# Softplus sum on one engine, a projection split between prefix sums, and a choice number written by ScalarE, in a linear-attention and mixture-of-experts kernel

### Which function is being tuned?

```python
q = softplus(to_z(x @ Wq.T + bq)); k = softplus(to_z(x @ Wk.T + bk)); v = to_z(x @ Wv.T + bv)
kv  = cumsum(k[:, :, :, None] * v[:, :, None, :], axis=1)
k1  = cumsum(k, axis=1)
num = einsum('zsD,zsDe->zse', q, kv)
den = sum(q * k1, axis=-1, keepdims=True)
attn = (num / den) @ Wo.T + bo
...
topk_probs, topk_idx = top_k(softmax(x @ gate_w.T), 2)   # then the two experts' gelu FFNs, weighted
...
x = x + layernorm(attn(layernorm(x)))
x = x + layernorm(ffn(layernorm(x)))
```

### What was edited?

- The softplus sum of q and k becomes one operation of 128x1024. It runs on VectorE, with both relu halves read from PSUM, for sequences from the sixth on (j of 5 and up). For j below 5 it runs on GpSimd, with both relu halves in SBUF (`f_relu`).
- ScalarE does abs and relu of the q half, and then of the k half; each pair waits only for its own half of the projection.
- PE no longer starts a step with the whole projection of q and k. Its order is: kv sum 0 of the first chunk, projection of q, kv sum 1, k1 sum and state, projection of k. In all chunks the two kv sums stand ahead of the k1 sum, and VectorE's products are reordered to match.
- The number of the first choice (`rows[..., D + 1]`) is written by ScalarE behind its copy of the top values, in place of VectorE's cast.

```diff
+        def on_gpsimd(j):
+            return isinstance(j, int) and j < 5
...
             def keep_top(at):
...
+                act.wait_ge(meta, j * 2 + 1)
+                act.activation(rows[p][:, :, D + 1], topi[:, :, 0], ACT.Copy).then_inc(meta, 1)
...
-                    act.wait_ge(qk_mm, j + 1)
                     wait(act, soft_sum, j)
-                    wait(act, soft_sum_k, j)
                     for k in range(2):
-                        act.activation(f_abs[:, k * S:(k + 1) * S], qk_ps[:, k * S:(k + 1) * S], ACT.Abs,
-                                       bias=b_qk[:, k:k + 1]).then_inc(soft_a, 1)
-                    for k, positive in enumerate((f_relu[:, 0:S], qk_ps[:, S:2 * S])):
-                        act.activation(positive, qk_ps[:, k * S:(k + 1) * S], ACT.Relu,
-                                       bias=b_qk[:, k:k + 1]).then_inc(soft_a, 1)
+                        act.wait_ge(qk_mm, j * 2 + k + 1)
+                        half = slice(k * S, (k + 1) * S)
+                        act.activation(f_abs[:, half], qk_ps[:, half], ACT.Abs, bias=b_qk[:, k:k + 1]).then_inc(soft_a, 1)
+                        positive = f_relu if on_gpsimd(j) else qk_ps
+                        act.activation(positive[:, half], qk_ps[:, half], ACT.Relu, bias=b_qk[:, k:k + 1]
+                                       ).then_inc(soft_a, 1)
...
+            def kv_sums(at, c, k):
...
+                pe.wait_ge(outer, j * NT + c + 1)
+                wait(pe, m_prod, before - 2 + k)
...
+                pe.matmul(kv_ps[k][:], tri_s, kv[c % 2][:, k * 512:(k + 1) * 512], start=True, stop=True
+                          ).then_inc(cum, 1)
+
+            def k_sums(at, c):
...
-                wait(pe, m_prod, before - 2)
+                wait(pe, m_prod, j * PRODS[NT] + PRODS[c])
                 if c == 0:
                     wait(pe, m_whole, j * 2)
...
+            def prefix(at, c):
+                kv_sums(at, c, 0)
+                kv_sums(at, c, 1)
+                k_sums(at, c)
...
+            def projection_of(k):
+                pe.matmul(qk_ps[:, k * S:(k + 1) * S], w_qkv[:, k * D:(k + 1) * D], xnT[:], start=True, stop=True
+                          ).then_inc(qk_mm, 1)
...
+                kv_sums(at, 0, 0)
+                if F:
+                    pe.wait_ge(xnT_sb, F[0] + 1)
+                    wait(pe, qk_sb, F[0] * 2)
+                    projection_of(0)
+                kv_sums(at, 0, 1)
+                k_sums(at, 0)
                 if F:
                     j, p, r = F
-                    pe.wait_ge(xnT_sb, j + 1)
-                    wait(pe, qk_sb, j * 2)
-                    for k in range(2):
-                        m = pe.matmul(qk_ps[:, k * S:(k + 1) * S], w_qkv[:, k * D:(k + 1) * D], xnT[:],
-                                      start=True, stop=True)
-                    m.then_inc(qk_mm, 1)
-                prefix(at, 0)
-                if F:
+                    projection_of(1)
...
                 if F:
                     j, p, r = F
                     pe.wait_ge(soft_sum, j + 1)
-                    pe.wait_ge(soft_sum_k, j + 1)
...
-            def soft_plus_k(at):
+            def soft_plus(at):
                 j, p, r = at
                 hold(v, (soft_a, j * 6 + 6), (qkt_mm, j - 1), (cum, (j - 1) * NT * 2))
-                v.tensor_tensor(qkT[p][:, S:2 * S], f_ln[:, S:2 * S], qk_ps[:, S:2 * S], ALU.add).then_inc(soft_sum_k, 1)
+                v.tensor_tensor(qkT[p][:], f_ln[:], qk_ps[:], ALU.add).then_inc(soft_sum, 1)
...
-                wait(v, scattered[p], r * 2 * NT * 16)
-                v.tensor_copy(rows[p][:, :, D + 1], topi[:, :, 0]).then_inc(meta, 1)
...
-                k1_product(at, 0)
                 kv_product(at, 0, 0)
                 kv_product(at, 0, 1)
+                k1_product(at, 0)
...
                 if F:
-                    soft_plus_k(F)
+                    if not on_gpsimd(F[0]):
+                        soft_plus(F)
...
-                if F:
+                if F and on_gpsimd(F[0]):
...
-                    gp.tensor_tensor(qkT[p][:, 0:S], f_ln[:, 0:S], f_relu[:, 0:S], ALU.add).then_inc(soft_sum, 1)
+                    gp.tensor_tensor(qkT[p][:], f_ln[:], f_relu[:], ALU.add).then_inc(soft_sum, 1)
```

More of the change, by code:

```diff
@@ L236, in build @@
         qk_mm, v_mm, v_sb = sem("qk_mm"), sem("v_mm"), sem("v_sb")
-        soft_a, soft_sum, soft_sum_k = sem("soft_a"), sem("soft_sum"), sem("soft_sum_k")
+        soft_a, soft_sum = sem("soft_a"), sem("soft_sum")
         qkt_mm, qk_sb = sem("qkt_mm"), sem("qk_sb")
@@ L527, in step @@
                     j, p, r = F
-                    act.wait_ge(qk_mm, j + 1)
                     wait(act, soft_sum, j)
-                    wait(act, soft_sum_k, j)
                     for k in range(2):
-                        act.activation(f_abs[:, k * S:(k + 1) * S], qk_ps[:, k * S:(k + 1) * S], ACT.Abs,
-                                       bias=b_qk[:, k:k + 1]).then_inc(soft_a, 1)
-                    for k, positive in enumerate((f_relu[:, 0:S], qk_ps[:, S:2 * S])):
-                        act.activation(positive, qk_ps[:, k * S:(k + 1) * S], ACT.Relu,
-                                       bias=b_qk[:, k:k + 1]).then_inc(soft_a, 1)
+                        act.wait_ge(qk_mm, j * 2 + k + 1)
[4 more added lines that the diff above has]
+                                       ).then_inc(soft_a, 1)
                 guess(act, "aer", n)
                 if F:
-                    act.wait_ge(soft_a, j * 6 + 2)
+                    act.wait_ge(soft_a, j * 6 + 3)
                     act.activation(f_exp[:], f_abs[:], ACT.Exp, scale=-1.0).then_inc(soft_a, 1)
@@ L680, in _ @@
             pe.matmul(st_ps[0:1, 0:D], ones_row[0:1, 0:1], b_oc[:], start=False, stop=True).then_inc(bias_mm, 1)
-            def prefix(at, c):
+            def kv_sums(at, c, k):
                 if "M" not in at:
@@ L686, in prefix @@
                 j, p, r = at["M"]
-                n = j * NT + c
                 before = j * PRODS[NT] + PRODS[c]
+                pe.wait_ge(outer, j * NT + c + 1)
+                wait(pe, m_prod, before - 2 + k)
+                if c == 0 and k == 1:
+                    if isinstance(j, int) and j == B - 1:
+                        idle_products(qk_ps, 5)
+                    wait(pe, o_done, j)
+                pe.matmul(kv_ps[k][:], tri_s, kv[c % 2][:, k * 512:(k + 1) * 512], start=True, stop=True
+                          ).then_inc(cum, 1)
+            def k_sums(at, c):
+                if "M" not in at:
+                    return
+                j, p, r = at["M"]
                 qt, kt = qk[p][:, c, 0:D], qk[p][:, c, D:2 * D]
@@ L704, in prefix @@
                 m.then_inc(k1_mm, 1)
-                pe.wait_ge(outer, n + 1)
-                for k in range(2):
[L707 to L713, removed]
                 if c < NT - 1:
@@ L964, in k1_product @@
                 v.wait_ge(k1_mm, n + 1)
-                wait(v, m_red, n - 1)
                 v.tensor_tensor(prod[c % 2][:, :, DH, 0:DH], k1_ps.rearrange("p (h d) -> p h d", h=H),
@@ L984, in kv_product @@
                 v.wait_ge(cum, 2 * (j * NT + c) + k + 1)
+                if k == 0:
+                    wait(v, m_red, j * NT + c - 1)
                 v.tensor_tensor(prod[c % 2][:, hs, 0:DH, 0:DH],
@@ L1047, in indices @@
                 j, p, r = at
-                hold(v, (route, j * 10 + 5))
+                hold(v, (route, j * 10 + 5), (meta, j * 2))
                 for c in range(NT):
@@ L1133, in step @@
                     full_ends()
+                kv_product(at, 1, 0)
+                kv_product(at, 1, 1)
                 k1_product(at, 1)
                 refine(E_[0] if E_ else W_[0] + OFFSETS["W"])
-                kv_product(at, 1, 0)
-                kv_product(at, 1, 1)
                 keep_state(at, 1)
@@ L1145, in step @@
                 if F:
-                    soft_plus_k(F)
+                    if not on_gpsimd(F[0]):
+                        soft_plus(F)
+                kv_product(at, 2, 0)
+                kv_product(at, 2, 1)
                 k1_product(at, 2)
@@ L1149, in step @@
                     full_rows()
-                kv_product(at, 2, 0)
-                kv_product(at, 2, 1)
                 keep_state(at, 2)
@@ L1161, in step @@
                     choices(R)
-                k1_product(at, 3)
                 kv_product(at, 3, 0)
                 kv_product(at, 3, 1)
+                k1_product(at, 3)
                 if final:
```

### What does the profiler show before the change?

How to read it: one execution, slowest core, us unless ns; L and a number is a source line. 1 busy time by engine, 2 the same in 40 slices (tenths; PEclk the granted TensorE clock), 3 DMA queues, 4 the chain that set the end, 5 groups by cost and what they waited for, 6 DMA issues and landing times. The chain is left out here.

```text
span 650.9 us, 16177 instructions
## 1 busy us (share of the span) xinstructions
PE 552.0 (85%) x4038; PEld 450.2 (69%) x4039; DVE 502.6 (77%) x1610; ACT 470.3 (72%) x1513; POOL 438.7 (67%) x356
## 2 busy tenths in 40 slices
PE   7888899999999999999889999989999999993000
PEld 6645466566665656655579999979999999992000
DVE  4988899999999999999975756666555555553898
ACT  7987788998888898876376866545655565552895
POOL 0466666888888888888875777777776766663000
PEclk9999999999999999999999999999999999997555
DMA  9210031112222212111232333234332222223795
GB/s 351 69 32 17 1 98 62 43 62 83 75 77 73 68 34 82 62 62 58 89 105 58 101 88 90 83 91 127 107 91 73 63 69 74 72 65 104 234 289 161
DMA packets 53050, 59.32 MB, mean 91 GB/s; under 512 B 7389, under 2 KB 42338, under 8 KB 52737
## 3 DMA queue, kind: packets, MB, share of 16 engines
q1 hardware_dynamic: 44352, 41.60, 21.0%
q0 software_dynamic: 8640, 17.06, 7.9%
HBM read 31.98 MB, written 23.37 MB: 85 GB/s over the span
## 5 line engine op out<-in xcount | busy, mean ns | idle before, releaser
L1465 POOL DMA_INDIRECT ychoice<-f_abs,dest x142 | 157.2, 1107 | 65.7 <-issue 52.0
L1418 POOL DMA_INDIRECT bucket<-rows,slot x128 | 126.8, 991 | 34.9 <-issue 32.0
L1407 POOL TENSOR_TENSOR kv<-qk,vx 128x1024 f32<-128x1024 f32 x64 | 125.9, 1967 | 30.6 <-ACT qk L563 15.3
L712 PE MATMUL kv_ps<-kv,par 128*128 128x512 f32 x256 | 120.8, 593 | 0.0
L985 DVE TENSOR_TENSOR prod<-kv_ps,qk 128x512 f32<-128x512 f32 x128 | 84.0, 683 | 13.1 <-PE kv_ps L712 12.8
L1019 DVE TENSOR_REDUCE num<-prod 128x144 f32<-128x1152 f32 x64 | 86.0, 1344 | 0.5
L595 ACT ACTIVATE xgT_hi<-xv_ps 128x256 fp32r<-128x256 f32 x71 | 27.3, 384 | 77.8 <-PE xv_ps L794 77.7
L1307 DVE TENSOR_TENSOR f_abs<-small,prod 128x256 f32<-128x256 f32 x71 | 30.1, 424 | 54.7 <-PE small L893 54.4
L893 PE MATMUL small<-W,f_exp 128*128 x576 | 70.1, 274 | 0.7 <-DVE f_abs L1307 0.7
L893 PE MATMUL small<-W,f_ln 128*128 x560 | 68.1, 274 | 0.0
L893 PEld LDWEIGHTS small<-W,f_exp 128*128 128x128 f32 x576 | 67.3, 191 | 0.9 <-issue 0.9
(11 more groups left out here) (217 smaller groups left out, 1419.9 us busy)
## 6 DMA issues: line engine op xcount, KB each, us to landing
xe<-bucket SPq DMA_DIRECT2D x36, 132.0 KB
xn<-bucket SPq DMA_DIRECT2D x35, 132.0 KB
xe<-in_x SPq DMA_DIRECT2D x16, 256.0 KB, 3.5
xr<-in_x SPq DMA_DIRECT2D x16, 256.0 KB, 3.2
x_all<-x SPq DMA_DIRECT2D x16, 256.0 KB, 2.4
qkT<-ychoice SPq DMA_DIRECT2D x16, 256.0 KB, 3.3
out<-rows SPq DMA_DIRECT2D x16, 256.0 KB, 2.9
W<-in_wexp SPq DMA_DIRECT2D x1, 2584.0 KB, 11.0
```

Source lines behind the costliest of these rows:

```text
L712: pe.matmul(kv_ps[k][:], tri_s, kv[c % 2][:, k * 512:(k + 1) * 512], start=True, stop=True).then_inc(cum, 1)
L1407: gp.tensor_tensor(kv[c % 2][:].rearrange("p (h e d) -> p h e d", h=H, d=DH), qk[p][:, c, D:2 * D].rearrange("p (h d) -> p h d", h=H)[:, : ...
L1418: gp.indirect_dma_start(out=bucket, out_offset=bass.IndirectOffsetOnAxis(ap=slot[p][:, n:n + 1], axis=0), in_=rows[p][:, n // 2, :], in_of ...
L1465: gp.indirect_dma_start(out=ychoice, out_offset=bass.IndirectOffsetOnAxis(ap=dest[q][:, k:k + 1], axis=0), in_=yv[q][:, k, :], in_offset=N ...
```

### What were the times without the change?

| | us |
|---|---|
| median of 3 runs | 653.12 (653.06 to 656.46) |
| profiled execution: its time / its span | 652.71 / 650.9 |
| busy in the span: PE, VectorE (DVE), ScalarE (ACT), GpSimd (POOL) | 552.0, 502.6, 470.3, 438.7 |
| attention stage, 30 to 310 us: PE, DVE, ACT, POOL busy | 254.67, 260.92, 239.08, 226.09 of 280 |
| expert stage, 310 to 550 us: PE, DVE, ACT, POOL busy | 231.93, 153.38, 142.87, 175.16 of 240 |

### Faster or slower?

The kernel now needs 1.8% more time.

The changed kernel takes 664.4 to 667.7 us (one execution of four, at 674.5, ran at a lower clock and is left out) against 653.3 us before: a ratio of 1.0175, 95% interval 1.0148 to 1.0202. It became slower by about 11 us. The forecast was 646.5 us.

What follows compares the result with a forecast made beforehand. No engine alone was taken to set the 19.17 us full step. Gains of 2 us in eleven full steps and 4.5 us in early steps, 6.5 of 653.1 us, gave 646.5 us, range 641.5 to 652.0.

Steps and rivals of the forecast that it cites:

- The step that failed: Start of a full step: VectorE waits 0.48 us as projection precedes kv sums on PE; without it VectorE would allow 18.7 us.
- ScalarE holds against the gain: Full steps: ScalarE is gapless except waits for PE and gains about 0.23 us, so only 0.2 us is saved per step.
- The longer sum on VectorE: Full steps: VectorE's sum doubles from 0.67 to about 1.34 us but its 0.74 us cast goes, so work stays level.
- its way to the slower side: Longer sum delays transposes, qk copy and outer product; 0.7 us in eleven steps, 660 us; slower by over 0.5%: 0.08.
- GpSimd off the path: Full steps: GpSimd loses its half of the softplus sum, which is off the path; its consumers seldom wait for it.
- ScalarE stalling for the indices: Full steps, slower side: ScalarE stalls for the indices, part of 0.7 us in each of eleven steps; slower chance 0.08.
- The early steps: Five early steps, GpSimd doing the whole sum: a gain of 1.1 us in each of four, 4.5 us.
- the prediction's two reasons: Early steps: VectorE loses 0.67 us of sum; fourth-chunk sums no longer stand behind PE's 1.08 us wait for VectorE's num.
- Where it has room: Five early steps: GpSimd keeps the whole softplus sum and has room for it, while VectorE loses 0.67 us.

### Why was the prediction wrong?

The prediction said 646.5 us, a gain of 2 us in the full steps and of 4.5 us in the early ones. The kernel took 664 to 668 us against 653.3, 1.75% more.

**Main cause: PE reached a kv sum that has to wait for `o`, with the k half of the projection and the next chunk's sums behind it.** In the changed kernel PE issues the k half behind kv sum 1 of the first chunk, and that sum waits for `o`, which VectorE forms at the end of the previous sequence. PE stood still 0.48 us there in each full step. With only this half moved up, ahead of kv sum 1, the kernel took 656.2 us, 1.3% less than the changed one, and a full step 19.91 instead of 20.58 us. The whole projection in front gave 656.8 us and 19.92 us. Taking away the wait for `o` gave 660.4 us and a step of 19.88 us. The new order alone, on the kernel before, cost 10 us.

The delay has two ways to ScalarE, and no run separates them. ScalarE waited up to 0.70 us for the k half. And PE started the kv sums of the second chunk 5.60 us after the step's start, against 4.87 to 4.88 in the three kernels with the short step; VectorE waited 0.72 us for them, and ScalarE's normalise started 0.03 us behind what VectorE makes after them. In the trace the second way ended last, 0.1 us behind the end of ScalarE's own list.

**The step that failed.** The prediction said that VectorE waits at the step's start because the projection runs ahead of the kv sums, and that moving half of it behind them would help. It counted VectorE's wait of 0.48 us and did not ask what the old place of the projection was good for. It filled PE's time until `o` was there. The wait for `o` stood in the code (`wait(pe, o_done, j)` ahead of kv sum 1), but it never showed in the profile before, as the projection hid it. VectorE's waits for kv sums did not shrink but grew, from 0.48 + 0.17 = 0.65 us in a step to 0.68 + 0.72 + 0.17 = 1.57. And its wait at the step's start was no limit: with the k half moved up it was 0.82 us, longer than the changed kernel's 0.68, and the step was shorter all the same.

**ScalarE holds against the gain: right, but sized too mildly.** The prediction named ScalarE's waits for PE as what would limit the gain. It left out the new wait that the split itself brings to ScalarE. Its idle time in a step went from 1.87 to 2.88 us.

**The longer sum on VectorE: a real second cause that was taken as level.** VectorE's work did stay level (18.21 and 18.37 us in a step). But the sum grew by 0.53 us (0.67 to 1.20) ahead of the state that PE waits for, and the cast that went away lay behind it. The new sum alone cost 3.7 us, 0.53 us in a full step; PE's wait for the state rose from 0.21 to 0.70 us. Level work on an engine says nothing when the part that grows and the part that goes lie on two sides of a point where another engine waits. The prediction had this as its way to the slower side, at 0.7 us a step; it had part of the mechanism, and gave all ways to the slower side a chance of 0.08.

**GpSimd off the path: right in the full steps.** Its busy time in a step fell from 16.83 to 15.49 us and nothing was gained. With the longer sum it waited up to 2.33 us for the copy of q and k.

**ScalarE stalling for the indices: did not happen.** The copy of the choice number took 0.21 us, straight behind the copy of the top values. The new order with the choice number on ScalarE took 1.0100 times the time before, the new order with the cast left on VectorE 1.0153 times. So the choice number did not cost in this comparison. How much it gained isn't settled: a quiet step differs by 0.12 us (20.04 and 20.16), and the profiled execution of the latter had two falls of the clock of about 3 us each.

**The early steps: the gain was there to be had.** The prediction gave them 4.5 us. From the exp of j=1 to that of j=6 the kernel before takes 92.2 us, the changed one 90.9, and the kernels with the projection whole in front or with the k half moved up 87.2. So 5.0 us of gain stood behind the same fault, and 1.3 us were realised; which of the prediction's two reasons made it was not tested. But the first step lost 2.7 us, and with the k half moved up 2.8. With the new sum alone it lost 1.2 us, with the new order alone 0.9. GpSimd's whole sum takes 2.34 us there where its half took 1.27, PE waits for it, and in the changed kernel its clock falls. The changed kernel's timeline and a window of 4 us behind it:

```profile
22.02 1.09 PE L851 MATMUL qk_ps<-par,qkT 128*128 128x128 f32 x8 [2.20 <-POOL qkT L1446]
```

```profile
24.00:28.00 4.00, 4.00 (x23) 2.94 (x21) 3.34 (x5) 1.82 (x10) 3.69 (x2) 0.68 0.20 57
```

The granted clock of the same 4 us was 1.00 before. "Where it has room" was judged by GpSimd's busy share; PE waits for this sum, and in the first step it is on the path.

**Adding up.** In a full step the order costs 1.01 us alone and the sum 0.53 us alone, 1.54 together; both with the choice number cost 1.43. Over nine steps that is 12.8 us of the 14.2 lost by j=15. With the k half moved up a step is still 0.76 us longer than before. The sum alone accounts for 0.53 of it. For the rest no run was made. The trace points to VectorE's refinement, which now stands behind the kv products: from ScalarE's exp to its normalise it is 2.52 us before (199.52 to 202.04) and 2.76 us with the k half moved up (200.84 to 203.60, 0.03 us behind the refinement), 0.24 more. ScalarE's work in a step is also 0.32 us more there (17.28 and 17.60).

### What carries over to other kernels?

Before moving work out from in front of a wait, look in the code for the waits that this work hides: a profile shows no idle time for them. Ask of each piece moved who needs it first; here a piece of 1 us, placed behind a gate, made a full step 0.7 us longer, as two other engines had to wait for what came behind the gate. And when work on one engine is exchanged one for one, check on which side of the point where others wait each of the two lies.

### What did the runs show of the hardware?

**A GpSimd operation can hold up VectorE in SBUF.** The product `o` took 0.68 us with its reciprocals in PSUM. With them in SBUF, its median was 1.34 us and its longest 4.05, and the one shown took 1.54, begun 0.99 us into an outer product of GpSimd. The reciprocal ahead of it, with one input in SBUF, ran within the same outer product and took 0.55 us, against 0.56 with its output in PSUM. The cast of 128x4 numbers was held up like `o`. In the kernel before it took 0.74 us inside an outer product of GpSimd and ended within 0.03 us of it; in the kernel with the new sum alone GpSimd's outer product ended at 192.72, the cast began at 192.85, and it took 0.23:

```profile
208.63 1.98 POOL L1407 TENSOR_TENSOR kv<-qk,vx 128x1024 f32<-128x1024 f32 x1
...
209.90 0.74 DVE L1059 CAST rows<-topi 128x4 f32<-128x4 uint32 x1
```

```profile
190.77 1.95 POOL L1410 TENSOR_TENSOR kv<-qk,vx 128x1024 f32<-128x1024 f32 x1 [1.55 <-ACT qk L567]
...
192.85 0.23 DVE L1062 CAST rows<-topi 128x4 f32<-128x4 uint32 x1
```

So part of the cast's price was its place and not its work. The Trainium skill, "SBUF — State Buffer", section "SBUF: two separate sides", describes the shared port pair as an exclusive lock, taken for the whole instruction by a GpSimd operation or by a VectorE operation in a 2-port mode or with two SBUF inputs, the last only against a GpSimd operation that reads SBUF. The trace agrees for `o`: 1.34 us with two SBUF inputs, 0.68 with one in PSUM.

**A wait on TensorE can cost its clock too.** In the kernel with the new order alone, behind a wait of 1.92 us the granted clock fell from 1.00 to 0.50, and the step took 3.1 us more; behind a wait of 2.20 us in the first step of the changed kernel it was 0.68 over 4 us. Such falls also stood in the profiled executions with the k half moved up, with the whole projection in front and with the reciprocals in SBUF, behind waits of 1.9 to 2.2 us. But most steps with a wait of 1.8 to 1.9 us kept the full clock, and with the new sum alone a wait of 2.22 us in the first step did too (1.00 from 20 to 28 us). So this is a risk that the longer gap brings and not a sure cost. The Trainium skill, "TensorE: Matmul & The Clock Gate", section "Part 1: The HAM clock gate (the "warmup" mystery)", has the same two levels of 1.2 and 2.4 GHz, set by how busy the engine has been.
